# Setup weights through eight banks at once, first expert tile's tokens ahead of its weights, six of eight weight chunks copied to bfloat16

### What does this kernel compute?

```python
# layer 0: x is [8, 4096, 1024]
xn = layernorm(x)
q_w, k_w, v_w = (softmax(basis @ c.T, axis=0) for c in (q_coeffs, k_coeffs, v_coeffs))
o_w = basis @ o_coeffs.T                      # basis [1024, 64], coeffs [128, 64]
# M <- sigmoid(decay) * M + k_t v_t ; s_t = q_t M ; s = s @ o_w.T * out_scale
x = x + s * silu(ffn0(xn))
# layer 1
xn = layernorm(x)
xi = xn @ W_in + b_in
a  = exp(-8 * sigmoid(xi @ W_ga + b_ga) * softplus(a_param))
h_t = a_t * h_(t-1) + sqrt(1 - a_t**2) * sigmoid(xi @ W_gx + b_gx)_t * xi_t
s  = h @ W_out + b_out
# mixture of 8 experts, one per token: W1 [8, 1024, 4096], W2 [8, 4096, 1024]
e  = argmax(xn @ Wg + bg)
x  = x + s * silu(gelu(xn @ W1[e]) @ W2[e])
```

### What does the change do?

The four setup products go to eight PSUM banks at once, each weight with its own maximum, exponential and bfloat16 buffers. The two first gathers of tokens and the clearing of `xg` go ahead of the first tile's weights; the first tile's token transposes no longer wait for the other engines' end of stage A; the clearing of `x1g` and `s2g`, with its wait for all stores, goes into unit 3 of stage M. Chunks 1, 2, 3, 5, 6, 7 of experts 1 to 7 are copied: 42 copies in place of 28, four ahead of stage A's loop, four in each of its chunks 0 to 6, ten in stage M.

```diff
--- before.py
+++ after.py
@@ -35,8 +35,9 @@
 WCOL = 8192
 
 
-CAST_J = (1, 3, 5, 7)
-CASTS_IT = len(CAST_J)
+CAST_J = (1, 2, 3, 5, 6, 7)
+CASTS = (NEXP - 1) * len(CAST_J)
+CASTS_IT = 4
 RB = 5
 YR = 3
 OR = 6
@@ -253,7 +254,7 @@
     k.brow = S("brow", [2, D], BF16)
     k.ones2 = S("ones2", [2, 128], BF16)
     k.b1p = S("b1p", [128, 8], F32)
-    k.cols = S("cols", [128, 16], F32)
+    k.cols = S("cols", [128, 25], F32)
     k.Mst = S("Mst", [128, 128], F32)
     k.hcar = S("hcar", [128, FC], F32)
     k.bst = [S(f"bst{i}", [128, 12], F32) for i in range(2)]
@@ -277,7 +278,8 @@
         t, o = at[n]
         k.su[n] = t[0:s[0], o:o + s[1]]
     k.wTf = k.xTf[:, :]
-    k.wTb = k.xi_bf[:, 0:1024]
+    k.wTe = [k.xT1[:, i * 2048:(i + 1) * 2048].bitcast(F32) for i in range(2)] + [k.xn1f[:, :]]
+    k.wTb = [k.xi_bf[:, i * 1024:(i + 1) * 1024] for i in range(3)]
     k.btmp = k.aa[0:2, 0:D]
 
 
@@ -338,8 +340,9 @@
 
 
 
-def pool_cast(nc, k, e, j):
-
+def pool_cast(nc, k, n):
+
+    e, j = 1 + n // len(CAST_J), CAST_J[n % len(CAST_J)]
     nc.gpsimd.dma_start(k.wbf[j][(e - 1) * 128:e * 128, :].rearrange("p (a b) -> p a b", b=2048),
                         k.wt[j][e * 128:(e + 1) * 128, :].rearrange("p (a b) -> p a b", b=2048)).then_inc(k.cast_st, 16)
 
@@ -352,7 +355,7 @@
 def pool_program(nc, k):
     g = nc.gpsimd
     k.last_xs, k.last_tok = g.to_reg(NEXP * T - 1), g.to_reg(T - 1)
-    k.last_w, k.last_b = g.to_reg(NEXP * 128 - 1), g.to_reg((NEXP - 1) * 128 - 1)
+    k.last_w, k.last_b = g.to_reg(NEXP * 128 - 1), [g.to_reg((e + 1) * 128 - 1) for e in range(NEXP - 1)]
 
     g.wait_ge(k.small_ld, 16 * N_SMALL)
     for n in L1W:
@@ -360,6 +363,10 @@
             g.dma_start(k.w[n][:, hh * 4096:(hh + 1) * 4096].rearrange("p (a b) -> p a b", b=2048),
                         k.l1w_in[n][:, hh * 4096:(hh + 1) * 4096].rearrange("p (a b) -> p a b", b=2048)
                         ).then_inc(k.w_ld[n], 16)
+    cast = 0
+    while cast < CASTS_IT:
+        pool_cast(nc, k, cast)
+        cast += 1
     for it in range(NCH):
         g.wait_ge(k.idx_rdy, it + 1)
         for sb in range(NSUB):
@@ -367,18 +374,22 @@
             g.wait_ge(k.ap1b, q + 1)
             g.indirect_dma_start(k.xsd[:, :], bass.IndirectOffsetOnAxis(k.idx[:, q:q + 1], 0),
                                  k.xn1b[sb][:, :].bitcast(U32), None).then_inc(k.xs_st[sb], 16)
-        if it + 1 < NEXP:
-            for i, j in enumerate(CAST_J):
-                if i == CASTS_IT // 2 and it:
-
-                    for st in k.s2_st:
-                        g.wait_ge(st, 16 * it)
-                pool_cast(nc, k, it + 1, j)
+        for i in range(CASTS_IT):
+            if i == CASTS_IT // 2 and 1 <= it < NCH - 1:
+
+                for st in k.s2_st:
+                    g.wait_ge(st, 16 * it)
+            if it < NCH - 1:
+                pool_cast(nc, k, cast)
+                cast += 1
 
 
     g.wait_ge(k.tab, 1)
-    if CAST_J:
-        g.wait_ge(k.cast_st, 16 * (NEXP - 1) * CASTS_IT)
+    for st in k.xs_st:
+        g.wait_ge(st, 16 * NCH)
+    g.wait_ge(k.m_zero, 2)
+    for i in range(2):
+        pool_gather(nc, k, k.xg_ld[i], k.xg[i][:, :].bitcast(U32), k.xsd[:, :], k.xidx[:, i:i + 1], k.last_xs)
     for i in range(XR):
         g.wait_ge(k.x1_st[i], 16 * len(range(i, NG, XR)))
     pool_weights(nc, k, 0, 0)
@@ -389,19 +400,12 @@
     k.banks.wait_full(g, ("lg", NCH - 1))
     pool_weights(nc, k, 0, 3)
     pool_weights(nc, k, 0, 4)
-    for st in k.xs_st:
-        g.wait_ge(st, 16 * NCH)
-    g.wait_ge(k.m_zero, 2)
-    for i in range(2):
-        pool_gather(nc, k, k.xg_ld[i], k.xg[i][:, :].bitcast(U32), k.xsd[:, :], k.xidx[:, i:i + 1], k.last_xs)
     k.banks.wait_full(g, ("gx", NCH - 1, FC - 1))
     pool_weights(nc, k, 0, 5)
     k.banks.wait_full(g, ("ga", NCH - 1, FC - 1))
     pool_weights(nc, k, 0, 6)
     k.banks.wait_full(g, ("wo", NG - 1, 1))
     pool_weights(nc, k, 0, 7)
-    wait_chunks(g, k)
-    g.wait_ge(k.m_zero, 2 + 2 * YR)
     for u in range(8 * NT):
         (t, j), (st, r) = unit(u), step(u)
         if t + 1 < NT:
@@ -411,8 +415,16 @@
             k.banks.wait_full(g, ("xt", st))
             g.wait_ge(k.oi_rdy, st + 1)
             pool_gather(nc, k, k.xg_ld[st % 2], k.xg[st % 2][:, :].bitcast(U32), k.xsd[:, :], k.xidx[:, st + 2:st + 3], k.last_xs)
-        if r == 3 and st < NT:
+        if st == 1 and r == 0:
+            wait_chunks(g, k)
+            g.wait_ge(k.m_zero, 2 + 2 * YR)
+            pool_x1s2(nc, k, 0)
+        if r == 3 and 1 <= st < NT:
             pool_x1s2(nc, k, st)
+        if r in (3, 6) and cast < CASTS:
+
+            pool_cast(nc, k, cast)
+            cast += 1
         if r == 7 and st >= 2:
             pool_store(nc, k, st - 2)
     pool_store(nc, k, NT - 2)
@@ -432,7 +444,9 @@
 def pool_weights(nc, k, t, j):
 
     if t and j in CAST_J:
-        pool_gather(nc, k, k.w_mld[j], k.wsl[j][:, :], k.wbf[j][:, :], k.widx[:, t:t + 1], k.last_b)
+
+        nc.gpsimd.wait_ge(k.cast_st, 16 * len(CAST_J) * min(t, NEXP - 1))
+        pool_gather(nc, k, k.w_mld[j], k.wsl[j][:, :], k.wbf[j][0:min(t, NEXP - 1) * 128, :], k.widx[:, t:t + 1], k.last_b[min(t, NEXP - 1) - 1])
     else:
         pool_gather(nc, k, k.w_mld[j], k.wsl[j][:, :], k.wt[j][:, :], k.widf[:, t:t + 1], k.last_w)
 
@@ -460,19 +474,16 @@
 def pe_setup(nc, k):
     pe, P = nc.tensor, k.banks.tile
     pe.wait_ge(k.small_ld, 16 * N_SMALL)
-    PT = P[6].bitcast(BF16)
     for i, n in enumerate("qkvo"):
-        if i:
-            pe.wait_ge(k.su_exp, i)
-        pe.matmul(P[0][:, :], k.su["cT" + n], k.su["basT"][:, 0:512], start=True, stop=True)
-        pe.matmul(P[1][:, :], k.su["cT" + n], k.su["basT"][:, 512:1024], start=True, stop=True).then_inc(k.su_w, 1)
-        if n != "o":
-            pe.wait_ge(k.su_norm, i + 1)
-            if i:
-                pe.wait_ge(k.su_nat, i)
-            for ic in range(FC):
-                tr = pe.transpose(PT[:, ic * 128:(ic + 1) * 128], k.wTb[:, ic * 128:(ic + 1) * 128], k.sm["idb"][:, :])
-            tr.then_inc(k.su_tr, 1)
+        pe.matmul(P[2 * i][:, :], k.su["cT" + n], k.su["basT"][:, 0:512], start=True, stop=True)
+        pe.matmul(P[2 * i + 1][:, :], k.su["cT" + n], k.su["basT"][:, 512:1024], start=True, stop=True).then_inc(k.su_w, 1)
+    for i in range(3):
+
+        pe.wait_ge(k.su_norm, i + 1)
+        for ic in range(FC):
+            tr = pe.transpose(P[2 * i].bitcast(BF16)[:, ic * 128:(ic + 1) * 128], k.wTb[i][:, ic * 128:(ic + 1) * 128],
+                              k.sm["idb"][:, :])
+        tr.then_inc(k.su_tr, 1)
     pe.wait_ge(k.su_end, 2)
 
 
@@ -755,8 +766,8 @@
         pe_a(nc, k, it, it - 1, it + 1)
     pe.drain().then_inc(k.pha, 1)
 
+    pe_xt(nc, k, 0)
     pe.wait_ge(k.pha, 3)
-    pe_xt(nc, k, 0)
     for u in range(8 * NT + 2):
         if u < 8 * NT:
             t, j = unit(u)
@@ -833,11 +844,11 @@
     st.mark(a.activation(k.dTc[:, :], lnd, AF.Exp, scale=128.0))
     for i in range(3):
         a.wait_ge(k.su_max, i + 1)
-        a.activation(k.wTf[:, 0:512], P[0][:, :], AF.Exp, bias=cols[:, 6:7])
-        a.activation(k.wTf[:, 512:1024], P[1][:, :], AF.Exp, bias=cols[:, 6:7]).then_inc(k.su_exp, 1)
+        a.activation(k.wTe[i][:, 0:512], P[2 * i][:, :], AF.Exp, bias=cols[:, 16 + 3 * i:17 + 3 * i])
+        a.activation(k.wTe[i][:, 512:1024], P[2 * i + 1][:, :], AF.Exp, bias=cols[:, 16 + 3 * i:17 + 3 * i]).then_inc(k.su_exp, 1)
     a.wait_ge(k.su_w, 4)
-    a.activation(k.owT[:, 0:512], P[0][:, :], AF.Identity, scale=su["oscale"])
-    a.activation(k.owT[:, 512:1024], P[1][:, :], AF.Identity, scale=su["oscale"]).then_inc(k.su_end, 1)
+    a.activation(k.owT[:, 0:512], P[6][:, :], AF.Identity, scale=su["oscale"])
+    a.activation(k.owT[:, 512:1024], P[7][:, :], AF.Identity, scale=su["oscale"]).then_inc(k.su_end, 1)
     a.wait_ge(k.su_end, 2)
 
 
@@ -1092,6 +1103,10 @@
     a.wait_ge(k.mm2, UNIT[t, 3] + 1)
     if t >= 2:
         a.wait_ge(k.silu, 2 * (t - 1))
+    else:
+
+        for st in k.s2_st:
+            a.wait_ge(st, 16 * NCH)
     for n in range(2):
         a.copy(k.ys[t % 2][:, n * 512:(n + 1) * 512], k.banks.tile[4 + n][:, :]).then_inc(k.y_half, 1)
 
@@ -1142,27 +1157,27 @@
     st.mark(v.tensor_tensor(k.Dmask[:, :], k.Dmask[:, :], su["trim"], OP.mult))
     st.mark(v.tensor_copy(k.winb[:, :], su["winf"]))
     st.mark(v.tensor_copy(k.woutb[:, :], su["woutf"]))
-    PT = P[6].bitcast(BF16)
+    for i in range(3):
+        v.wait_ge(k.su_w, i + 1)
+        neg, mx, m2 = (cols[:, 16 + 3 * i + o:17 + 3 * i + o] for o in range(3))
+        st.mark(v.reduce_max(mx, P[2 * i][:, :], axis=AX.X))
+        st.mark(v.reduce_max(m2, P[2 * i + 1][:, :], axis=AX.X))
+        st.settle()
+        st.mark(v.tensor_tensor(mx, mx, m2, OP.max))
+        st.settle()
+        v.tensor_scalar_mul(neg, mx, -1.0).then_inc(k.su_max, 1)
+    for i in range(3):
+        v.wait_ge(k.su_max, i + 1)
+        v.wait_ge(k.su_exp, i + 1)
```

(44 more changed lines are left out.)

### What does the profiler show before the change?

The page is one execution under the profiler, slowest core; times in us unless marked ns, Lnnn a source line. Parts: engine busy times, 40 slices in busy tenths (PEclk is TensorE's granted clock), DMA queues, the critical chain, the costliest instruction groups (busy, mean ns, idle before and its releaser), DMA issues.

```text
span 2431.4 us, 32865 instructions; the slowest of 8 cores (2395.9 to 2431.4 us)
## 1 busy us (share of the span) xinstructions
PE 1996.5 (82%) x10384; PEld 948.7 (39%) x10384; DVE 1021.3 (42%) x2002; ACT 861.5 (35%) x1295; POOL 555.5 (23%) x540
## 2 busy tenths in 40 slices
PE   2479797888788796649988889888898898988997
PEld 1144343434343342214433344444444443444443
DVE  3546566666666655512323223322232332222333
ACT  1345556757575665512211112111121121211221
POOL 0000101001010101104433234333243343333442
PEclk9768788989899998869999999999999999999999
DMA  9359877897978693971375671676817657385100
GB/s 197 77 99 138 154 130 131 133 154 132 144 132 135 109 146 78 179 144 47 92 177 155 175 191 56 172 182 155 215 58 178 191 118 202 120 198 160 47 21 3
DMA packets 89421, 323.76 MB, mean 133 GB/s; under 512 B 48358, under 2 KB 49126, under 8 KB 78248
## 3 DMA queue, kind: packets, MB, share of 16 engines
q0 software_dynamic: 70848, 268.87, 56.0%
q1 hardware_dynamic: 16704, 51.13, 6.5%
q10 hardware_dynamic: 1704, 1.65, 0.3%
HBM read 1194.58 MB, written 121.24 MB: 541 GB/s over the span
## 4 chain that ended last, share of the span: by engine, by line
PE 60%; DMA 18%; DVE 8%; issue 6%; ACT 6%; DVEq 0%; SPq 0%; ACTq 0%; POOL 0%; POOLq 0%
PE ps L768 18%; PE ps L790 17%; DMA wsl<-wt,widf 16%; PE ps L484 9%; PE ps L644 5%; PE ps L529 2%; DMA s2d<-aa 2%; PE ps L776 2%; DVE xi L1257 2%; PE ps L574 1%; PE ps L552 1%; ACT aa L904 1%; ACT aa L906 1%; ACT L137 1%; DVE bst L1181 1%
## 5 line engine op out<-in xcount | busy, mean ns | idle before, releaser
L768 PE MATMUL ps<-wsl,xgT 128*128 128x512 bf16 x2496 | 616.3, 392 | 162.3 <-DMA wsl<-wt,widf 105.2
L790 PE MATMUL ps<-wsl,hT 128*128 128x512 bf16 x2496 | 595.9, 382 | 0.0
L1079 ACT ACTIVATE hb<-ps 128x512 bf16<-128x512 f32 x312 | 186.3, 597 | 1041.1 <-PE ps L768 1034.9
L1662 DVE COPY hT<-ps 128x512 bf16<-128x512 bf16 x312 | 132.1, 423 | 866.5 <-PE ps L776 853.4
L768 PEld LDWEIGHTS ps<-wsl,xgT 128*128 128x128 bf16 x2496 | 245.8, 100 | 471.1 <-issue 204.8
L790 PEld LDWEIGHTS ps<-wsl,hT 128*128 128x128 bf16 x2496 | 233.3, 99 | 225.8 <-issue 8.3
L348 POOL DMA_INDIRECT wsl<-wt,widf x160 | 163.5, 1022 | 437.3 <-PE ps L790 332.9
L348 POOL DMA_INDIRECT wsl<-wbf,widx x152 | 150.3, 989 | 402.3 <-PE ps L790 390.9
L644 PE MATMUL ps<-w_W_out,xi_bf 128*128 128x512 bf16 x512 | 135.6, 430 | 64.8 <-DVE xi_bf L1273 64.8
L368 POOL DMA_INDIRECT xsd<-xn1b,idx x32 | 41.2, 1286 | 583.9 <-DVE idx L1407 577.4
L484 PE MATMUL ps<-xi_bf,w_W_ga 128*128 128x512 bf16 x512 | 134.6, 420 | 25.4 <-ACT aa L904 25.4
(11 more groups left out here) (201 smaller groups left out, 2252.3 us busy)
## 6 DMA issues: line engine op xcount, KB each, us to landing
wbf<-wt POOLq DMA_DIRECT2D x28, 2048.0 KB, 38.2
xr<-x SPq DMA_DIRECT2D x32, 512.0 KB, 7.0
x1d<-xr SPq DMA_DIRECT2D x32, 512.0 KB, 35.0
s2d<-cc SPq DMA_DIRECT2D x16, 512.0 KB, 16.8
s2d<-aa SPq DMA_DIRECT2D x16, 512.0 KB, 11.2
wsl<-wt,widf POOLq DMA_INDIRECT x160, 2.7
wsl<-wbf,widx POOLq DMA_INDIRECT x152
w_W_in<-W_in POOLq DMA_DIRECT2D x2, 1024.0 KB, 16.7
```

What stands on the lines that cost most here:

```text
L768: mm = pe.matmul(pb[:, :], k.xgT[t % 3][:, ic * 128:(ic + 1) * 128], k.wsl[j][:, ic * 512:(ic + 1) * 512], start=(ic == 0), stop=(ic == FC ...
L790: mm = pe.matmul(B.tile[4 + 2 * (jq // 4) + n][:, :], k.hT[q % 2][:, hh * 128:(hh + 1) * 128], k.wsl[jq][:, 4096 + hh * D + n * 512:4096 + ...
L1079: a.activation(k.hb[u % 2][:, :], pb[:, :], AF.Gelu).then_inc(free, 1)
L1662: v.tensor_copy(k.hT[u % 2][:, :], pb.bitcast(BF16)[:, 0:512]).then_inc(free, 1)
```

### How fast was the old version?

| | |
|---|---|
| time, median of 3 runs | 2421.97 us (2417.17 to 2426.79) |
| profiled execution's own time | 2432.43 us |
| its span on the slowest core (core 5) | 2431.4 us |
| spans of the 8 cores | 2395.9 to 2431.4 us |
| granted TensorE clock, mean of a core | 0.908 to 0.932 |
| TensorE matmul busy | 1996.5 us, 82% |
| VectorE, ScalarE, GpSimd busy | 1021.3, 861.5, 555.5 us |
| GpSimd's DMA queue | 268.87 MB, 56.0% of the 16 engines |
| chain that ended last | PE 60%, DMA 18% (16% of it `wsl<-wt,widf`), DVE 8% |

### What was expected?

The prediction took serial setup, the hand-over from stage A to stage M and the DMA queue at each change of expert as bounds. It summed 14 + 22 + 84 - 36 = 84 us of gain, so 2338 us, range 2285 to 2390.

### Did it help?

Run time went up by 2.5%.

The changed kernel is slower: it took 2477.07, 2484.04 and 2485.27 us (mean 2482) beside a median of 2421.04 us before, against a forecast of 2338 us. The ratio of the times is 1.025, 95% interval 1.0216 to 1.0285.

The account below looks back on a forecast made before the run.

Parts of the forecast that it names:

- Setup: Start of the kernel: with eight banks products run ahead and VectorE follows closely, an estimated 14 us less, on the path.
- The hand-over: Stage A to stage M: both waits leave the start, the store wait returns in unit 3; 22 of 33 us gained.
- Changes of expert: Stage M: two more copied chunks save queue time, 12 us a change plus 2 us of lower clock; 84 us for six.
- The ten copies in stage M: First 150 us of stage M: about 13 us each, backlog of 30 to 50 us meets expert 1's weights; net 36 us lost.
- The four early copies: Ahead of stage A's loop: they fall where the DMA is mostly idle; no term in the sum.
- strongest way to the other side: Stage M: ten copies at some 38 us each hold back gathers for 250 us more; about 2450 us; chance of slower 0.03.

### Why the forecast of a gain was wrong

**The main cause.** The 14 added copies cost more than they save, because they take DMA time that TensorE or VectorE then waits for. The ten in stage M cost 106 us (with a sixteenth of their bytes the kernel took 2362.4 us, with all of them 2468.3 us), the four ahead of stage A 60 us (2408.2 against 2468.3 us). All three kernels issue the same copies and gather from a bfloat16 table that is given as an input, so it is the bytes. The kernel with 2468.3 us also leaves out GpSimd's waits for finished copies, which the other two keep; those waits cannot be what it loses by, and against the changed kernel with them, about 2482 us, the costs would come out 14 us higher.

**Setup: right, a little low.** The forecast was 14 us from running the four products ahead. The first chunk's products start 18.6 us sooner (56.6 against 75.2 us). About 16 of these arrive at the end of stage A: with the copies as before it ended at 1007.8 us as a mean of the cores, against 1021.2 to 1026.1 us on the four cores of the kernel before whose clock stayed highest (0.923 to 0.932).

**The hand-over: a somewhat smaller sum, with another cause.** The forecast was 22 us: 33 from the start of stage M, less what VectorE's late wait for stores takes back. The gap from stage A's last matmul to stage M's first fell from 36.2 to 2.1 us on core 2, but a stall of about 18 us follows (513 matmuls instead of 612 in the first 110 us, also in a kernel with only the former 28 copies). It is no wait for stores, which had all landed when VectorE's clearing began at 1107.4 us: an empty gather for tile 1 is queued behind the 2 MB of the first tile's chunk 7, which can only be issued at the end of stage A. Starting sooner met weights still on the way. The net is about 16 us. With only the copies put back to the former 28, setup and hand-over together gave 28 us (2389.6 us from two runs, against 2417 us for the kernel before, run beside it).

**Changes of expert: about right.** The forecast was 14 us for each of the six later ones. With its ten copies in stage M shrunk the changed kernel took 2362.4 us; with the four early ones' 60 us taken off too, the six-of-eight kernel would stand at 2302 us, where four of eight took 2389.6 us. That is 87 us over seven changes, 12 each. The subtraction takes it that the two costs simply add, but stage M alone says nearly the same: 1275.9 us with six of eight and the copies shrunk, 1359.3 us with four of eight (means of eight cores), 83 us.

**The ten copies in stage M: the step that failed, by size.** The forecast gave each 13 us of the queue, the price of a float32 gather at 160 GB/s, let most of them run in the idle DMA time of the first 150 us, and charged a net loss of 36 us at the first change of expert. Slices of 2.5 us between 1110 and 1210 us after the change, bytes written; five copies are issued there:

```profile
GB/s 0 105 105 210 203 13 210 0 143 213 211 351 228 151 92 134 92 144 79 131 92 131 105 92 118 105 53 196 290 243 170 157 108 118 105 105 92 111 144 92
```

Where copies run the rate is mostly 92 to 131 GB/s. I estimate 110, so 2.1 MB take some 19 us and ten of them 190 us, not 130. Two a tile are 38 us where a tile lasts 29 us at full clock: the queue falls behind from the first tile on, expert 1's weights queue behind it, and the last copy is issued only at 1383.2 us, 311 us into stage M. The two taken together, 106 us of loss against some 12 us saved at that change, leave a net of about 94 us where the forecast had 36.

**The four early copies: the term that was missing.** The forecast said that they fall where the DMA is mostly idle (35% busy between 60 and 120 us) and gave them no price. But the first chunk's own four copies follow them, and eight copies at 19 us are 150 us of work. The engines were full from 60 to 260 us, the stores of x1 on another queue took a median of 78.5 us instead of 8.7 on the same core, the loads behind them came late and VectorE stood still for 61.8 us. That whole wait reached the end: with these four shrunk stage A ended 62 us sooner and the kernel 60 us.

**The account.** 2417 - 16 (setup, as it arrives) - 34 (start of stage M) + 18 (its first stall) - 87 (seven changes) + 60 (early copies) + 106 (copies in stage M) = 2464 us. The kernel with all copies that gathers from the given table and leaves out GpSimd's waits for copies took 2468 us, the changed kernel itself about 2482. Only the first three terms are tested by this: read from traces, they give 32 us where the kernel with the former copies gained 28. The last three are differences of measured times and lead back to 2468 us by themselves. What the 14 us between 2468 and 2482 are stays open; the mean spans of the cores are the same. The forecast's strongest way to the other side, copies slower than gathers that hold back all behind them, was the one that came true, half as strong as told there, with a chance that was far too low.

### What carries over to other kernels?

Price a copy by a row of that copy, not by a gather that reads and writes the same number of bytes: here 19 us against 13 us. Before work is put into idle DMA time, add up the queue's work from there to the next moment that needs it; a busy share of 35% over 60 us has no room for 150 us of copies, and transfers on other queues that share the engines pay as well. An empty transfer still waits for its turn, so a stage that starts sooner must also have its last bytes queued sooner.

### What did the runs show of the hardware?

- A full queue slows transfers on another one several times over: between 60 and 300 us, stores of 0.5 MB on SyncE's queue took a median of 78.5 us from issue to landing beside eight copies on GpSimd's queue. Before the change, without the four early copies, it was 8.7 us on the same core (21.9 us on the slowest), and 10.1 us where the four early copies were shrunk. The Trainium skill, "DMA: Bandwidth & Descriptors", section "Queues, rings and completion order", says that each DMA engine takes turns between the queues that have work for it. These times agree with shared engines; how finely they take turns no run here shows.
- A copy from DRAM to DRAM that turns float32 into bfloat16 writes about 110 GB/s per core with all 8 cores at it (an estimate from slices of 92 to 131), while a gather from the same float32 table into SBUF writes about 160 and a bfloat16 gather up to 420. Whether the write to DRAM or the other cores' traffic makes the difference was not tried.
- After a long wait for weights TensorE ran at its lower clock level for a while: after one of 17.8 us the first eight matmuls took 3.57 us instead of 1.73, as at 1.2 GHz instead of 2.4. After one of 1.6 us (at 1349.1 us) they took 1.89. In the stretch from 1182 to 1442 us the granted clock was 0.81, and 0.99 with the copies shrunk.
